# Graph network with a GRU: when x + h2 is stored, where the gate biases are summed, and what the r gate waits for

## The edit

The `x + h2` tiles are stored each as it is made, the weights `hh_r` are staged between the fifth and the sixth. The four gate biases are loaded after the edges' loads, two of them into `va` in place of `za`, and POOL adds them where VectorE did so between the p tiles. The r gate's wait for all twelve split pieces becomes a wait for four at node tiles 0, 4 and 8; the wait for `agg_f`, which `agg_lo` implies, goes.

```diff
@@ sync queue
-            sp.wait_ge(S["x1_made"], NT)
-            for t, a in ((br_b, b_ih[0:D]), (bz_b, b_ih[D:2 * D]), (za[0], b_hh[0:D]), (za[1], b_hh[D:2 * D])):
-                sp.dma_start(t[:, :], a.partition_broadcast(P)).then_inc(S["gate_bias"], 16)
-            stage_weights("hh_r")
-            for n in range(NT):
+            for n in range(NT):
+                if n == NT // 2:
+                    stage_weights("hh_r")
                 sp.wait_ge(S["xh_made"], n + 1)
                 sp.dma_start(xh_stash[:, n, :], xt[:, n, :]).then_inc(S["xh_stored"], 16)
...
             stage_weights("ih_r")
-
+            for j in range(2):
+                sp.wait_ge(p_stored[j], 16 * (NT // 2))
+            for t, a in ((br_b, b_ih[0:D]), (bz_b, b_ih[D:2 * D]), (va[0], b_hh[0:D]), (va[1], b_hh[D:2 * D])):
+                sp.dma_start(t[:, :], a.partition_broadcast(P)).then_inc(S["gate_bias"], 16)
+
+            sp.wait_ge(S["gate_sums"], 2)
             sp.wait_ge(S["RT_lo"], 6)
@@ POOL, after the edges
+            pool.wait_ge(S["gate_bias"], 64)
+            pool.tensor_tensor(br_b[:, :], br_b[:, :], va[0][:, :], ALU.add).then_inc(S["gate_sums"], 1)
+            pool.tensor_tensor(bz_b[:, :], bz_b[:, :], va[1][:, :], ALU.add).then_inc(S["gate_sums"], 1)
@@ VectorE, p tiles
                 if n == KC:
-
-                    dve.wait_ge(S["gate_bias"], 64)
-                    dve.tensor_tensor(br_b[:, :], br_b[:, :], za[0][:, :], ALU.add)
-                    link(dve.tensor_tensor(bz_b[:, :], bz_b[:, :], za[1][:, :], ALU.add))
                     cntb_copy(0)
@@ VectorE, r gate
+            dve.wait_ge(S["gate_sums"], 2)
             for n in range(NT):
                 dve.wait_ge(S["r_done"], n + 1)
@@ TensorE, r gate
             pe.wait_ge(S["split_lo"], END_RAW["ih_r"])
-            pe.wait_ge(S["agg_f"], 3 * KC)
-            pe.wait_ge(S["agg_lo"], 3 * KC)
             for n in range(NT):
                 if n >= 2:
                     r_state(n)
+
+                if n % KC == 0:
+                    pe.wait_ge(S["agg_lo"], KC * (n // KC + 1))
                 product(bank[n % 2], nodes(RT, n), weights("ih_r"), start=False).then_inc(S["r_done"], 1)
```

More of the change, by code:

```diff
@@ L309, in build_gnn @@
             r_done r_sum r_made n_done n_hn n_mul n_bias n_sum n_made z_done z_sum z_gate z_diff z_mul z_new z_scaled
-            z_base z_out dve_chain pool_chain gate_bias n_bias_loaded""".split()
+            z_base z_out dve_chain pool_chain gate_bias gate_sums n_bias_loaded""".split()
         S = {n: ctx.enter_context(nc.semaphore("s_" + n)) for n in names}
```

## The computation

```python
h = jnp.maximum(_layernorm(x), 0.0)                   # h2 in the kernel
m_in = jnp.concatenate([h[src], edge_attr], axis=1)
m = jax.nn.relu(m_in @ W1.T + b1) @ W2.T + b2
agg = jax.ops.segment_sum(m, dst, num_segments=1250)
gi = agg @ W_ih.T + b_ih
gh = h @ W_hh.T + b_hh
i_r, i_z, i_n = jnp.split(gi, 3, axis=1)
h_r, h_z, h_n = jnp.split(gh, 3, axis=1)
r = jax.nn.sigmoid(i_r + h_r)
z = jax.nn.sigmoid(i_z + h_z)
n = jnp.tanh(i_n + r * h_n)
h_new = (1.0 - z) * n + z * h
x = x + h + gamma * (h_new - run_mean) * jax.lax.rsqrt(run_var + 1e-05) + beta
```

## Where the time went without the edit

| | |
|---|---|
| time, median of 3 runs | 796.76 us (796.56 to 797.15) |
| the profiled execution's own time | 796.74 us |
| its span | 794.8 us |
| TensorE busy | 735.4 us (93%) |
| VectorE busy | 576.7 us (73%) |
| ScalarE busy | 354.1 us (45%) |
| POOL busy | 222.2 us (28%) |
| POOL adding two 128x512 tiles (x + h2) | 1338 ns each |
| chain that ended last | TensorE 60%, issue 11%, VectorE 7%, DMA 3% |

### One profiled run, no edit

How to read it: one execution, slowest core, us unless ns; L and a number is a source line. 1 busy time by engine, 2 the same in 40 slices (tenths; PEclk the granted TensorE clock), 3 DMA queues, 4 the chain that set the end, 5 groups by cost and what they waited for, 6 DMA issues and landing times.

```text
span 794.8 us, 10433 instructions
## 1 busy us (share of the span) xinstructions
PE 735.4 (93%) x3461; PEld 585.0 (74%) x3461; DVE 576.7 (73%) x1064; ACT 354.1 (45%) x669; POOL 222.2 (28%) x222
## 2 busy tenths in 40 slices
PE   4579997999999998978999999999999899999996
PEld 2356664888888887866777777777768688788785
DVE  6789998575643445777999999999974451433898
ACT  8684331111231001526888888888862330212110
POOL 1000000000000001437777777777500000355232
PEclk9899998999999999998999999999999899999999
DMA  7177875010011120787888878888802010110343
GB/s 248 50 233 231 281 247 161 1 54 1 1 67 41 40 94 17 231 305 235 256 260 262 261 240 257 253 242 245 268 2 88 20 53 1 54 53 27 96 146 126
DMA packets 58950, 114.19 MB, mean 144 GB/s; under 512 B 5812, under 2 KB 27560, under 8 KB 56334
## 3 DMA queue, kind: packets, MB, share of 16 engines
q1 hardware_dynamic: 39838, 59.32, 23.4%
q0 software_dynamic: 13360, 43.79, 17.7%
q10 hardware_dynamic: 5696, 10.37, 3.7%
HBM read 92.28 MB, written 21.17 MB: 143 GB/s over the span
## 4 chain that ended last, share of the span: by engine, by line
PE 60%; issue 11%; DVE 7%; DMA 3%; POOL 1%; ACT 1%; POOLq 0%; SPq 0%; DVEq 0%; ACTq 0%
PE ps L1323 22%; PE ps L1462 5%; PE ps L1475 5%; PE ps L1476 5%; PE ps L1464 5%; PE ps L1463 5%; PE ps L1545 3%; PE ps L1417 3%; PE ps L1416 3%; PE ps L1451 2%; DMA p_table<-va 2%; DMA te<-h_stash 1%; PE ps L1484 1%; DVE tb L1260 1%; PE ps L1305 1%
## 5 line engine op out<-in xcount | busy, mean ns | idle before, releaser
L484 POOL DMA_INDIRECT gathered<-p_table,srcI x167 | 158.0, 946 | 65.6 <-issue 48.5
L471 POOL TENSOR_TENSOR xt<-x,h 128x512 f32<-128x512 f32 x10 | 13.3, 1338 | 327.9 <-ACT h L634 327.9
L1061 DVE TENSOR_TENSOR ps<-ps,gathered 128x1024 f32<-128x1024 f32 x84 | 101.9, 1213 | 3.9 <-DMA gathered<-p_table,srcI 3.9
L1069 DVE SCALAR_TENSOR_TENSOR m_lo<-ps,m_hi 128x1024 fp32r<-128x1024 f32 x84 | 100.6, 1198 | 0.0
L654 ACT ACTIVATE m_hi<-ps 128x1024 fp32r<-128x1024 f32 x84 | 85.4, 1017 | 10.1 <-DVE ps L1061 8.8
L1416 PE MATMUL ps<-u_hi,AT 128*128 128x512 f32 x200 | 77.9, 389 | 0.0
L1417 PE MATMUL ps<-u_lo,AT 128*128 128x512 f32 x200 | 77.8, 389 | 0.0
L1462 PE MATMUL ps<-W1b_hi,eaT_hi 128*128 128x512 f32 x167 | 73.6, 441 | 2.7 <-DVE m_lo L1069 2.0
L1475 PE MATMUL ps<-m_hi,hot 128*128 128x512 f32 x167 | 66.0, 395 | 0.8 <-DVE m_lo L1069 0.8
L1464 PE MATMUL ps<-W1b_hi,eaT_lo 128*128 128x512 f32 x167 | 66.5, 398 | 0.0
L1463 PE MATMUL ps<-W1b_lo,eaT_hi 128*128 128x512 f32 x167 | 66.4, 398 | 0.0
(11 more groups left out here) (254 smaller groups left out, 1629.4 us busy)
## 6 DMA issues: line engine op xcount, KB each, us to landing
ea<-in_edge_attr SPq DMA_DIRECT2D x41, 256.0 KB, 4.4
turned<-outgoing SPq DMA_DIRECT2D x10, 1024.0 KB, 8.7
stage<-turned SPq DMA_DIRECT2D x9, 1024.0 KB, 4.9
raw<-in_L_gnn_W_hh SPq DMA_DIRECT2D x3, 1024.0 KB, 6.4
raw<-in_L_gnn_W_ih SPq DMA_DIRECT2D x3, 1024.0 KB, 6.8
gathered<-p_table,srcI POOLq DMA_INDIRECT x167, 4.2
h_stash<-h ACTq DMA_DIRECT2D x10, 256.0 KB, 4.5
p_table<-va ACTq DMA_DIRECT2D x10, 256.0 KB, 3.3
```

The lines of the kernel that those rows point to most:

```text
L484: pool.indirect_dma_start(out=gathered[b][:, j * D:(j + 1) * D], out_offset=None, in_=p_table[:, :], in_offset=bass.IndirectOffsetOnAxis(a ...
L1061: dve.tensor_tensor(psQ[n % QB][:, 0:k], psQ[n % QB][:, 0:k], gathered[n % GB][:, 0:k], ALU.add)\
L1069: dve.scalar_tensor_tensor(m_lo[n % MB][:, 0:w], psQ[n % QB][:, 0:w], 0.0, m_hi[n % MB][:, 0:w].bitcast(f32), ALU.max, ALU.subtract).then_ ...
```

## Timing with the edit

The edit saved 0.97% of the run time.

The changed kernel took 789.92 us (median of 4 runs, 789.09 to 790.02) against 796.95 us of the kernel before beside it: a ratio of 0.9903 with a 95% interval of 0.9881 to 0.9924. In a second measurement, beside runs of the kernel before of its own, it took 790.16 us against 796.38 us: 0.9927 (0.9905 to 0.9949).

What follows compares the result with a forecast made beforehand. The prediction took TensorE to set the pace in the gate stage and stay the limit afterwards. It summed 796.76 - 3.5 (r gate's wait) - 0.4 (stores and VectorE additions) = 792.9 us, between 791.6 and 794.6.

Steps and rivals of the forecast that it cites:

- So the 3.5 us go: Gate stage, before the first r product: TensorE's longest wait, for the last low halves of the aggregated messages, disappears, saving 3.5 us.
- the gain reaches the end: After the r gate's wait: TensorE stays the limit and its later waits follow from its own products, so the gain persists.
- the stores and VectorE's additions ahead of the edges bring 0.4 us: Before the edges: spreading stores and dropping two VectorE additions moves the bias sum at 352.33 by tenths only, counted 0.4 us.
- POOL's two additions cost nothing: After the edges: they fall beside VectorE's splitting while TensorE is still busy with state products; nothing counted.
- The way to the slower side: Before the edges: earlier traffic delays the last p_table store, 7.02 us not 2.06; edges 5.0 us late, 798.3 us; slower 0.03.

## Afterwards

### Why the prediction was wrong

The forecast was 3.9 us faster: 3.5 for a wait of TensorE that goes, 0.4 for the stores and VectorE's additions. Measured were 7.0 us, and 6.2 us in the second measurement. The direction was right and the wait did go; a term of the sum was missing, the slow work behind the wait.

**Main cause.** TensorE no longer waits for the last split pieces of the aggregated messages before the r gate. That saves 3.5 us of standing still and another 2.8 us in the r gate's 252 products, nearly all of it because the granted clock had fallen to half in that stand and the first twelve products behind it ran 0.43 us apart instead of 0.23. With only the r gate's waits changed, the kernel took 0.9932 of its time (0.9913 to 0.9950); with the rest of the change but the old wait it took 0.9997 (0.9983 to 1.0011).

**The step that failed: TensorE's wait list has an entry of 3.5 us, "So the 3.5 us go", and nothing else was put into the sum for the r gate.** The wait was read rightly, and it did go, with no new wait in its place. The failure was to take the entry for the whole price, which was 6.3 us in the traces. A wait's entry counts the time up to the next instruction, and the slow time behind it is booked as busy. It could be seen in the profile before: the profile page's row of the granted clock, in 40 slices of 19.9 us and in tenths, has an 8 in the 32nd, from 616 to 636 us, where this wait lies. The row of the kernel before:

```profile
PEclk9899998999999999998999999999999899999999
```

The row of the changed kernel, with a 9 there:

```profile
PEclk9999998999999999998999999999999999999999
```

By shorter stretches the clock of the kernel before is 0.80 while TensorE stood, 0.50 and 0.60 in the two stretches of 3 us behind, and 1.00 from 630 us on; in the changed kernel it is 1.00 all through this work. The row has three more 8s. Those in the 7th slice and the 19th stay in the changed kernel: there, too, the clock was low, in the kernel before 0.51 from 131 to 135 us and 0.50 from 357 to 360 us, and no run tried to remove these. The one in the 2nd slice is gone, but the change doesn't touch that code, and with the old wait put back into the changed kernel the 8 is there again.

**That the clock, and not the wait itself, is the cause of 2.6 of the 2.8 us.** With the old wait put back into the changed kernel and 15 unused products, 3.43 us in all, filling it, the granted clock stayed at 1.00. The r gate's products started as late as with the wait alone, but all 252 took 57.42 us instead of 60.04, and the kernel took 0.9967 (0.9955 to 0.9980) of the time before, against 0.9997 without the 15. With no wait they took 57.16; these last 0.2 to 0.3 us came with the wait although the clock was full. The same 15 products in the kernel before gave 0.9981 (0.9967 to 0.9996), 0.3 to 2.6 us off, while its r gate's products take 57.39 us in the trace. That one timing is smaller than its trace says. In the traced execution the code ahead of the added products was 2.7 us slower than in the kernel before: 1.4 us up to POOL's first gather, where VectorE's last sum into `va` waited 2.55 us for a store of `p_table` instead of 1.67, and 1.3 us in the edges. Whether that is so in the other executions, and why, is open.

The Trainium skill describes such a clock ("TensorE: Matmul & The Clock Gate", What's actually happening): two states, and "the default state is throttled, and activity releases the throttle". This case's trace agrees: 0.50 and 1.00, and the clock comes back while TensorE works. The same page of the Trainium skill (Wait — 56ns, not 53.3ns?) gives 426.7 and 215.7 ns from start to start at this width, for 1.2 and 2.4 GHz; the trace has 0.43 us, which agrees, and 0.23 us, a little longer.

**The step that the gain reaches the end: right.** The waits behind, 1.7 us for the n gate's first sum and 1.1 us for a weight's low half, kept their length, and the end moved by all that the r gate gained.

**The step that the stores and VectorE's additions ahead of the edges bring 0.4 us: not seen in the times.** With these parts changed and the old wait kept, the kernel took 0.9997 (0.9983 to 1.0011). From the first SAGE product to the first gather it was 223.9 us before and 224.2 after. The stores may still count in some executions: in the two other traces with the old stores that way took 225.3 and 225.5 us, and VectorE's last sum into `va` waited for a store after TensorE's products had ended; in the three others with the new stores it took 224.0.

**The step that POOL's two additions cost nothing: right in the time.** They run at 588.00 and 589.25, beside VectorE's six split pieces, and those do get slower. VectorE in order of time, kernel before:

```profile
589.41 5.83 DVE L1150 TENSOR_TENSOR RT_lo<-Racc,RT_hi 128x1024 fp32r<-128x1024 f32 x6 [1.13 <-ACT RT_hi L720]
```

Changed kernel:

```profile
588.55 7.55 DVE L1153 TENSOR_TENSOR RT_lo<-Racc,RT_hi 128x1024 fp32r<-128x1024 f32 x6 [1.13 <-ACT RT_hi L727]
```

That is 1.7 us more, but TensorE makes state products until 592.03, and its aggregation, which starts then, still takes 27.51 us.

**The way to the slower side**, a last store of `p_table` that takes 7.02 us and so delays the edges, did not come: it took 2.04 us.

### What to carry to other kernels

A wait of TensorE can have a price behind it as well as in it: read the granted clock and the count of products in the few microseconds after the wait, and add what they lost to what the wait list says. Where such a wait can't be split into smaller ones, work that is thrown away can keep the clock up, and here it gave back 2.6 us of 60.04 in the r gate at no delay. Split a wait for a whole stage into waits for what the next product reads, first where TensorE is the limit on both sides.

### What the runs showed of the hardware

In a stand of 3.5 us TensorE's granted clock fell to half, 0.50, in both traces that have this stand, and in the kernel before it came back about 5.3 us after TensorE had taken up work (623.97 to 629.23). It had been granted 1.00 up to the stand, in full work. With 15 unused products in the stand it stayed at 1.00. The shorter stand of 1.7 us ahead of the n gate left the clock at 1.00; no run tried a length in between. Busy time by stretch, kernel before:

```profile
686.00:688.40 2.40, 0.73 (x4) 0.28 (x2) 0.84 (x2) 0.11 (x1) 1.45 (x2) 1.00 0.00 0
688.40:692.00 3.60, 3.60 (x16) 2.99 (x17) 1.79 (x3) 1.04 (x2) 2.92 (x2) 1.00 0.00 0
```

In columns: stretch, length, busy us of TensorE, its weight loads, VectorE, ScalarE, POOL, and then the granted clock.

Beside POOL's two additions the six VectorE operations that make `RT_lo` took 1.7 us longer: 7.53 to 7.55 us in the four traces with the additions, 5.83 us in each of the three without.
